# A spectral filter on one Trainium2 core: in which order TensorE takes the four channel products of a unit and the small products between them

### What does this kernel compute?

```python
# x: (8, 256, 128, 128) = B, C, H, W
xf = fftshift(fft2(x, norm='ortho'))
center = abs(xf).mean(axis=1)[7x7 in the middle].reshape(B, 49)
params = relu(center @ w1 + b1) @ w2 + b2           # 3 numbers an image
kern = aniso_kernels(params)                        # one 7x7 kernel an image
filt = depthwise_conv7x7(real and imag of xf, kern)
out_f = einsum('bchw,oc->bohw', filt, wr)           # 256x256 over the channels
out = ifft2(ifftshift(out_f), norm='ortho').real + x
```

### What was edited?

On TensorE and ScalarE the two pairs of one tile are taken directly after each other. Slot s, which stood between them, comes after both, ahead of `spread`; slot s + 2 likewise comes after both pairs of the second tile, ahead of `gamma_spread`. ScalarE's copies follow the same order. VectorE, GpSimd and the DMA queues are not touched, and no instruction is added or removed.

```diff
                 if u >= 0:
                     mix(2 * u, 0)
+                    mix(2 * u, 1)
                 slot(p, s)
-                if u >= 0:
-                    mix(2 * u, 1)
                 if u >= 1:
                     spread(u - 1)
                 slot(p, s + 1)
                 if u >= 0:
                     mix(2 * u + 1, 0)
+                    mix(2 * u + 1, 1)
                 slot(p, s + 2)
-                if u >= 0:
-                    mix(2 * u + 1, 1)
                 if u >= -GLAG:
                     gamma_spread(u)
                 slot(p, s + 3)
@@ scalar
-                for i in range(4):
+                for e in range(2):
                     if u >= 0:
-                        z_rows(2 * u + i // 2, i % 2)
-                    slot(p, s + i)
+                        z_rows(2 * u + e, 0)
+                        z_rows(2 * u + e, 1)
+                    slot(p, s + 2 * e)
+                    slot(p, s + 2 * e + 1)
```

### What did one profiled run look like?

How to read it: one execution, slowest core, us unless ns; L and a number is a source line. 1 busy time by engine, 2 the same in 40 slices (tenths; PEclk the granted TensorE clock), 3 DMA queues, 4 the chain that set the end, 5 groups by cost and what they waited for, 6 DMA issues and landing times.

```text
span 1913.9 us, 36398 instructions
## 1 busy us (share of the span) xinstructions
PE 1799.8 (94%) x14962; PEld 1284.6 (67%) x14962; DVE 984.8 (51%) x2277; ACT 587.3 (31%) x1001; POOL 751.3 (39%) x516
## 2 busy tenths in 40 slices
PE   4776999999999999999999999999999999899996
PEld 1432776777667776677667777677666777677774
DVE  0024467445574465645574455744566446755552
ACT  1121333333323333233333333233242233232221
POOL 0000233443434334444334434344433443455555
PEclk9556999999999999999999999999999999899998
DMA  9653598879888798988888798888889867688873
GB/s 334 269 220 132 215 331 306 306 256 331 324 302 298 262 325 300 339 266 306 325 301 307 257 329 318 301 303 280 330 298 320 273 222 243 209 287 302 296 240 136
DMA packets 149258, 540.82 MB, mean 283 GB/s; under 512 B 17238, under 2 KB 17501, under 8 KB 149094
## 3 DMA queue, kind: packets, MB, share of 16 engines
q1 hardware_dynamic: 112230, 404.26, 62.1%
q0 software_dynamic: 36864, 134.23, 17.5%
HBM read 404.21 MB, written 134.22 MB: 281 GB/s over the span
## 4 chain that ended last, share of the span: by engine, by line
PE 93%; issue 2%; ACT 1%; DMA 1%; DVE 1%; SPq 1%; POOL 0%; DVEq 0%; POOLq 0%
PE ps L378 50%; PE ps L426 7%; PE ps L407 7%; PE ps L360 7%; PE ps L395 6%; PE ps L462 3%; PE ps L524 2%; PE ps L486 2%; PE ps L367 2%; PE ps L445 1%; DMA xn<-in_xn 1%; PE ps L533 1%; PE ps L454 1%; DVE gd L837 1%; PE ps L514 1%
## 5 line engine op out<-in xcount | busy, mean ns | idle before, releaser
L338 POOL TENSOR_TENSOR res<-res,zs 128x1024 f32<-128x1024 f32 x256 | 604.7, 2362 | 1073.7 <-DVE zs L852 1071.0
L378 PE MATMUL ps<-wrt_sb,xc 128*128 128x256 f32 x4096 | 1006.2, 394 | 0.0
L378 PEld LDWEIGHTS ps<-wrt_sb,xc 128*128 128x128 f32 x4096 | 764.0, 194 | 201.7 <-issue 103.1
L852 DVE SCALAR_TENSOR_TENSOR zs<-zs,wt,ps 128x256 f32<-128x256 f32 x1024 | 411.8, 474 | 348.2 <-PE ps L407 348.2
L568 ACT ACTIVATE zs<-ps 128x512 f32<-128x512 f32 x512 | 305.7, 597 | 769.1 <-PE ps L378 769.1
L865 DVE TENSOR_TENSOR res<-res,ps 128x512 f32<-128x512 f32 x512 | 317.3, 681 | 373.8 <-PE ps L426 324.1
L341 POOL DMA_DIRECT2D out<-res x256 | 146.4, 572 | 80.8 <-POOL res L338 63.2
L407 PE MATMUL ps<-dsb,expand_sb 8*128 8x256 f32 x2048 | 150.4, 408 | 29.3 <-issue 28.5
L360 PE MATMUL ps<-xn,proj_sb 128*32 128x512 f32 x1024 | 147.1, 699 | 30.9 <-DMA xn<-in_xn 23.7
L837 DVE SCALAR_TENSOR_TENSOR gd<-bmix,kn,gd 128x256 f32<-128x256 f32 x192 | 148.3, 837 | 27.4 <-ACT gd L568 26.8
L426 PEld LDWEIGHTS ps<-comb_sb,turned 32*128 32x128 f32 x4096 | 127.5, 188 | 44.8 <-issue 35.2
(11 more groups left out here) (128 smaller groups left out, 649.5 us busy)
## 6 DMA issues: line engine op xcount, KB each, us to landing
xn<-in_xn SPq DMA_DIRECT2D x256, 512.0 KB, 6.8
xc<-in_xc SPq DMA_DIRECT2D x256, 512.0 KB, 5.0
res<-in_xm SPq DMA_DIRECT2D x256, 512.0 KB, 5.1
out<-res POOLq DMA_DIRECT2D x256, 512.0 KB, 5.1
comb_sb<-in_comb SPq DMA_DIRECT2D x1, 256.0 KB
wrt_sb<-in_wrt SPq DMA_DIRECT2D x1, 256.0 KB
wrg_sb<-in_wrg SPq DMA_DIRECT2D x1, 256.0 KB
corner_sb<-in_corner SPq DMA_DIRECT2D x1, 197.0 KB
```

Of the source, the lines that this page charges most:

```text
L338: nc.gpsimd.tensor_tensor(v, v, zs[:, t % ZS, :, :], ALU.add).then_inc(r_add, 1)
L378: last = mm(ps[:, pair, C * i:C * (i + 1)], xc[:, t % XS, h, P * n:P * (n + 1)], wrt_sb[:, h, :], start=(h == 0), stop=(h == CH - 1))
L852: stt(v, v, wt[:, b % 2, n:n + 1], ps[:, 2 + j, C * e:C * (e + 1)], ALU.mult, ALU.add).then_inc(y_set, 1)
```

### What were the times without the change?

| | |
|---|---|
| median of 3 runs | 1916.46 us (1911.68 to 1924.76) |
| profiled execution, its own time | 1915.7 us |
| its span in the trace | 1913.9 us |
| TensorE (PE) busy | 1799.8 us, 94% |
| VectorE (DVE) busy | 984.8 us, 51% |
| ScalarE (ACT) busy | 587.3 us, 31% |
| share of the chain that ended last | PE 93%, of which the mix matmuls of L378 50% |
| mean of one ScalarE copy of 128x512 (L568) | 0.58 to 0.60 us |
| what PE waited for between 400 and 1900 us | 27.9 us in 12 waits, 25.1 of it in 8 waits before `spread` |
| mean clock granted to PE | 0.939 of full |

### Faster or slower?

Run time went up by 1.2%.

The changed kernel takes 1939.21 us (median of five, 1936.35 to 1941.38), the kernel before 1916.46 us; the ratio is 1.0117, with a 95% interval of 1.0081 to 1.0154. The change makes it slower by 1.2%, and the predicted 1906 us was on the wrong side. The profiled execution took 1936.92 us, its span is 1935.1.

A forecast was written before the change was run, and what follows sets the result against it. The prediction took TensorE, busy for 94% of the span, to bound the kernel: 1916.5 - 18 (switches saved) + 7 (bank A round trips) = 1905.5 us, given as 1906 us, 8 times in 10 between 1893 and 1924.

The forecast's parts named there:

- So only what the order does to TensorE counts: Whole kernel: TensorE is busy 94% of the span and waits only 27.9 us between 400 and 1900 us.
- The saving of 0.2 us for each place where two mixes are no longer parted: TensorE, mixes parted by a non-empty slot: 3.86 us becomes 3.65; 13 places x 7 images x 0.2 = 18 us saved.
- A transpose between two mixes gains nothing: Slots holding transposes between mixes: they seem to cost nothing extra, leaving about 16 of 23 slots an image.
- the waits before `spread`: Loops over the shared banks: same work between spread, weigh and gamma_spread, so they gain or lose nothing.
- The waits for bank A: Neighbouring slots sharing bank A, VectorE's reading for slot 22: 0.7 us there, about 1 us an image in all, 7 us back.
- few tenths on other pairs: Slot pairs other than the one at slot 22: a few tenths of a us, within about 1 us an image.
- The rival I named: ScalarE's copy queues behind the second mix's: 77 waits of 0.5 us, 38 us, 1937 us; slower by over 1% had 0.14.

### Why was the prediction wrong?

**The main cause.** TensorE ran the same matmuls more often at half clock, 1.2 instead of 2.4 GHz. In the profiles of the seven images that have small products the kernel before spends 81.9 us at 1.2 GHz and the changed one 150.2 us, 68.3 us more; at half speed that is 34 us of lost work. Less the 1.6 us an image that the order saves (11 us in seven images) and with 4 us of new waits this comes to 27 us, and the profiles differ by 25.1 over that stretch. The test: with the changed order left alone and 56 thin products an image (in the slots 0 and 13 of its 64) widened from 7 to 64 columns, which added work and kept the clock at 1.00 behind them in all but one place of the seven images, the time fell from 1939.2 to 1901.9 us, 1.2% above the kernel before to 1.0% below it. Over the seven images that was 42.6 us, with 88.8 us less at half clock; the same widening gave the order of before 22.0 us, so that most of the difference between the orders (25.1 us, then 4.5) went with the clock. A sentence of the Trainium skill bears on the sum: TensorE: Matmul & The Clock Gate, Terms, has the penalty as the time at the reduced clock times one minus the granted ratio. By it an estimate from the 68.3 us would be 34 us too, and the traces agree with it to within the 2 us between 27 and 25.

**Where it falls.** In the order of before the slot of small products between two mixes (the channel products), if it isn't empty, had a mix of 1.9 us behind it. The change puts a correction product, `spread` or `gamma_spread` (1.1 us), and then the next slot's products there. Slot 0 shows it: 3.1 us of 28 matmuls with 7 columns, `spread` of 8 partitions for 1.1 us, transposes, and only then mixes. The clock fell from 1.00 to 0.52 at `spread` and stayed there for 6.8 us, so that `spread` took 1.74 instead of 1.15 us and a pair of mixes 5.93 instead of 3.72. The unit of slots 0 to 3 went from 16.94 us (16.3 in four images of five) to 19.51. The neighbours alone don't decide it, though. Slot 13, 28 more matmuls of 7 columns, went the other way: its unit spent 6.1 us at half clock in the order of before, with a mix behind slot 12 and another behind slot 13, and 3.4 in the new one (19.34 and 17.56 us). And the unit of slots 24 to 27 takes 14.26 to 17.75 us in different images of one execution.

**"So only what the order does to TensorE counts", with every product at its row's duration: this was the step that failed.** I put together a new order from durations measured in the old one, all of them at full clock, as if a matmul's time belonged to the matmul. The trace of before already had the warning (timeline of PE):

```profile
903.77 4.27 PE L486 MATMUL ps<-nyq_sb,bmix 128*128 128x7 f32 x28
907.90 3.76 PE L378 MATMUL ps<-wrt_sb,xc 128*128 128x256 f32 x8
911.59 2.44 PE L360 MATMUL ps<-xn,proj_sb 128*32 128x512 f32 x16
```

The 28 matmuls of slot 13 took 4.27 us there where those of slot 0 took 3.19, and a mix behind them 3.76 instead of 1.9. I read neither as a sign of the clock, and no rival of mine had it. In its place the runs show 68.3 us more at half clock, where the prediction had none.

**The saving of 0.2 us for each place where two mixes are no longer parted: right in size, too many places.** At a like clock, with wide products in both orders, five units of an image are 0.2 us shorter each, one 0.5 and two 0.06, 1.6 us an image. I had 13 places and 2.6 us. A transpose between two mixes gains nothing, as assumed: the unit of slots 44 to 47, where the one such slot holds transposes, takes 13.03 us in either order. And the waits before `spread`, where the prediction expected no change, are 27.9 us in the seven images in either order.

**The waits for bank A, the one PSUM bank of the small products: right place, its follow-on missed.** I had 0.7 us an image for VectorE's reading after slot 22, and 0.64 was measured, six times in the seven images; the "few tenths on other pairs" didn't appear at all. But in four of those images the front product behind the wait ran at half clock (3.35 instead of 1.92 us in one of them). With that product moved two slots ahead, and the wait gone, the unit took 1.4 us less, and the kernel was 0.42% slower than before instead of 1.17%. How much of that is the wait and how much the product's new place isn't shown.

**The rival I named** (the second product of each of 11 neighbouring pairs of slots waits 0.5 us until bank A is read, 1937 us) came within 2 us of the time and was wrong: between 400 and 1900 us PE waits 5.7 us more than before, not 38. Its sum was off too: the slot tables of the listing have 13 neighbouring pairs and not 11, which at 0.5 us each would be 45 us and 1944. That it came near was luck; a number that fits is no evidence for the mechanism behind it.

**Not the pairs as such.** A unit is four mixes and four slots, 16 of them an image. With the old order in units 0, 3, 5 and 6 only, and mixes paired in the other twelve, the kernel was level with before (0.9995, 0.9969 to 1.0021). With the new order in those four alone it was slower by 0.66%.

**What stays open.** What makes the clock fall at one place and not at another is shown for the thin products of slots 0 and 13 alone, and there only by widening them. Unit 9 (slots 36 to 39), where PE waits 3.7 us ahead of `spread`, has 6.8 us at half clock in the new order and 4.1 in the old, 1.0 to 1.4 us an image. It wasn't tried alone. Nor is it known how much of the 8.5 us between the two kernels with wide products lies in the fill and in the last image, which differ by 11.4 and 8.7 us between profiles of kernels whose instructions there are the same or nearly so.

### What carries over to other kernels?

When products are reordered on TensorE, look at the granted clock of each stretch, and not at the sum of durations alone, and look in the trace before for products that take longer at some places than at others. Parting thin products (few columns) by a dense one helped at slot 0 (16.3 against 19.5 us for the unit) and not at slot 13. Where the time of a thin product hardly depends on its columns, wider moving data may pay, and it helped at both: 64 columns instead of 7 took the kernel before from 1919.6 to 1893.3 us, a ratio of 0.985. Such a change is worth trying before the order is touched. A place with a short wait can cost more than the wait, here 1.4 us on average for 0.64.

### What was unexpected of the hardware?

The granted clock fell to half while PE was busy without a gap: 6.80 us busy of 6.80 at a clock of 0.52, and 6.90 of 6.90 in the stretch before it. The Trainium skill, TensorE: Matmul & The Clock Gate, "What's actually happening", ties the lower clock to how busy TensorE has been; a busy time of 100% in the profile, with rows of 7 columns in it, did not keep the clock up here. The same 28 matmuls with 64 columns did, in the same order. The 28 matmuls of slot 0 with their weight loads took 3.19 us with 7 columns and 3.23 us with 64.
